# One loop turn for every two batches of a two-layer transformer kernel

## The edit

The loop's body is written out twice: eight phases, two batches, and three turns in place of six. The batch number that SyncE uses is now worked out from the turn. Phases and their order stay what they were, and the straight code ahead of the loop and behind it too.

```diff
-            with eng.Fori(1, NB - 1):
-                for n in range(4):
-                    run_phase(eng, 8 + n, n, tasks(n, True, True), library)
+            with eng.Fori(0, (NB - 2) // 2):
+                for n in range(8):
+                    run_phase(eng, 8 + n, n % 4, tasks(n % 4, True, True), library)
...
-            with sp.Fori(1, NB - 1) as b:
-                for n in range(4):
-                    group_phase(8 + n, n, True, True, b)
+            with sp.Fori(0, (NB - 2) // 2) as turn:
+                for n in range(8):
+                    group_phase(8 + n, n % 4, True, True, 2 * turn + (1 + n // 4))
```

## The computation

```python
x = x + attn_a(layernorm(x))   # 16 heads that share one q and k of 16 dims, causal
x = x + ffn(layernorm(x))      # silu(gate) * up -> down, FP4 blocks of 16
x = x + attn_b(layernorm(x))   # 16 heads, latent q and kv, rope, causal
x = x + ffn(layernorm(x))
```

## Where the time went without the edit

| | before |
|---|---|
| median of 3 runs | 4375.03 us (4372.15 to 4386.27) |
| the profiled execution's own time | 4370.12 us |
| its span | 4368.4 us |
| PE, DVE, POOL, ACT busy | 76%, 63%, 40%, 35% of the span |
| mean granted PE clock | 0.876 of full speed |
| instructions | 59116 |
| instruction queues (q8, q14) | 2.85 MB and 1.16 MB, 0.3% and 0.1% of 16 engines |
| store of batch 0, of batch 5 issued at | 915.4 us, 3540.4 us |

### Its profile

How to read it: one execution, slowest core, us unless ns; L and a number is a source line. 1 busy time by engine, 2 the same in 40 slices (tenths; PEclk the granted TensorE clock), 3 DMA queues, 4 the chain that set the end, 5 groups by cost and what they waited for, 6 DMA issues and landing times.

```text
span 4368.4 us, 59116 instructions
## 1 busy us (share of the span) xinstructions
PE 3327.2 (76%) x21180; PEld 1750.2 (40%) x21180; DVE 2758.8 (63%) x6518; ACT 1538.8 (35%) x3108; POOL 1743.3 (40%) x2542
## 2 busy tenths in 40 slices
PE   5558887778768887688776887678886778778876
PEld 3323443444434444354343443344443344434324
DVE  6844584856749566584656747486583856749437
ACT  2214333333323433233333333333333333333342
POOL 2621262633526244361543515354262633526216
PEclk8779888898979988899888998889897899879987
DMA  1022101121020210202102111112101121020210
GB/s 61 1 61 65 37 3 37 35 66 37 3 71 1 66 37 3 71 3 64 37 9 66 39 40 27 38 34 66 37 3 37 35 66 37 3 70 1 72 23 10
DMA packets 96908, 160.62 MB, mean 37 GB/s; under 512 B 13904, under 2 KB 33232, under 8 KB 95568
## 3 DMA queue, kind: packets, MB, share of 16 engines
q1 hardware_dynamic: 94704, 155.76, 13.9%
q10 hardware_dynamic: 1888, 0.84, 0.1%
HBM read 81.05 MB, written 58.72 MB: 32 GB/s over the span
## 4 chain that ended last, share of the span: by engine, by line
PE 34%; DVE 27%; POOL 14%; issue 12%; ACT 6%; DMA 5%; SPq 1%; POOLq 0%; ACTq 0%; DVEq 0%; another core or an unknown queue 0%
DVE NM L1480 7%; POOL HQ L756 4%; PE PS L1003 3%; PE PS L814 3%; PE PS L849 3%; DMA BIG<-content_parts_d 3%; PE PS L850 3%; PE PS L1138 3%; PE PS L1076 2%; POOL SC L750 2%; PE PS L944 2%; DVE ST L1386 2%; PE PS L1135 2%; PE PS L878 2%; POOL SC L706 1%
## 5 line engine op out<-in xcount | busy, mean ns | idle before, releaser
L1214 ACT ACTIVATE BIG<-PS 128x512 f32<-128x512 f32 (+3 forms) x1536 | 703.8, 489 | 1014.5 <-PE PS L850 1011.8
L1480 DVE TENSOR_REDUCE NM<-PS 128x1 f32<-128x512 f32 (+3 forms) x1536 | 798.7, 546 | 120.0 <-PE PS L835 87.6
L832 PE MATMUL PS<-BIG 128*128 128x512 f16 (+3 forms) x1536 | 487.5, 351 | 314.8 <-DVE NM L1480 225.4
L849 PE MATMUL PS<-BIG 128*128 128x512 f16 (+3 forms) x1536 | 524.7, 348 | 112.3 <-ACT BIG L1214 40.0
L1003 PE MATMUL PS<-WGU_hi,SC 128*128 128x352 f16 x2048 | 491.7, 332 | 57.8 <-DVE SC L1587 42.5
L680 POOL TENSOR_SCALAR_AFFINE_SELECT BIG<-BIG 128x512 f32<-128x512 f32 x256 | 178.7, 698 | 872.4 <-ACT BIG L1214 872.0
L850 PE MATMUL PS<-QX,KX 128*128 128x512 f16 (+3 forms) x1536 | 520.7, 346 | 0.0
L706 POOL TENSOR_TENSOR SC<-SC 128x512 f32<-128x512 f32 x128 | 161.9, 1264 | 767.8 <-DVE SC L1648 767.8
L832 PEld LDWEIGHTS PS<-BIG 128*128 128x128 f16 x1536 | 150.7, 100 | 578.2 <-DVE NM L1480 430.9
L814 PE MATMUL PS<-BIG,VB 128*32 128x512 f32 (+3 forms) x3072 | 359.8, 544 | 20.3 <-POOL BIG L680 20.2
L750 POOL TENSOR_TENSOR SC<-SC 128x352 f16<-128x352 f32 x256 | 238.2, 930 | 335.8 <-DVE SC L1424 325.4
(11 more groups left out here) (213 smaller groups left out, 6020.7 us busy)
## 6 DMA issues: line engine op xcount, KB each, us to landing
BIG<-rope_parts_d SPq DMA_DIRECT2D x192, 256.0 KB, 3.9
rope_parts_d<-SC SPq DMA_DIRECT2D x128, 256.0 KB, 2.4
BIG<-content_parts_d SPq DMA_DIRECT2D x128, 128.0 KB, 5.4
XU<-n_L_attn_a_hidden_states SPq DMA_DIRECT2D x8, 1024.0 KB, 6.4
content_parts_d<-SC SPq DMA_DIRECT2D x64, 128.0 KB, 2.6
XV<-XU SPq DMA_DIRECT2D x8, 1024.0 KB, 5.4
out_y<-XV SPq DMA_DIRECT2D x8, 1024.0 KB, 4.5
content_parts_d<-CLQ SPq DMA_DIRECT2D x32, 128.0 KB, 2.6
```

Source lines behind the costliest of these rows:

```text
L832: last = mm(o[:, 0:w], q[:, s, qt * P:(qt + 1) * P], kk[:, s, k0:k1], start=True, stop=not diagonal)
L849: mm(o[:, 0:q1 - q0], kk[:, s, kt * P:(kt + 1) * P], q[:, s, q0:q1], start=True, stop=False)
L1214: ac.activation(PT[:, n % 2, s, 0:q1 - q0], ring(u, kind)[:, 0:q1 - q0], ACT.Exp, scale=SCALE_B).then_inc(e_done, 1)
L1480: ve.tensor_reduce(out, o[:, 0:k1 - k0], AX.X, ALU.max, negate=True).then_inc(m_done, 1)
```

## Forecast, written ahead of the run

The boundary between turns, where every engine stands still, was taken to be on the path that sets the end; 4375 us less 15 us, between 11 us (idle time) and 19 us (turns), gave 4360 us, 4349 to 4370 us in 8 of 10 cases.

## Measured

The kernel needs nearly the same time, 0.24% less.

The kernel after takes 4361.92 us (median of 14 runs, 4355.7 to 4369.85), the one before 4372.82 us beside it (14 runs, 4361.01 to 4386.27). The ratio is 0.9976, with a 95% interval of 0.9965 to 0.9988: 10.9 us, or 0.25%, less by the medians.

The account below looks back on a forecast made before the run.

Parts of the forecast that it names:

- the boundary between turns is on the path: Between a turn's last phase and the next turn's first, all engines stand still, so the cost there sets the end.
- the jump itself is the excess: At the jump back, the next instructions are not at hand: 9.7 us idle each against 5.9 us at the loop's entry.
- the idle time of TensorE tells the whole: At turn starts, PE's idle time gives the saving: 3.8 us for each jump removed, 11 us for three.
- The size: Three jumps of five removed at turn ends save between 11 and 19 us, taken as 15 us.
- second bound: From mark to mark, the first turn takes 518.8 us, the others 525.0 us; three jumps give 3 x 6.2 = 19 us.
- first bound: PE's idle time at turn starts: 9.7 - 5.9 = 3.8 us saved per jump, 11 us for three.
- the likeliest class, faster by over 0.3%: Whole kernel ends below 4362 us; chance 0.57.
- it could end slower: New code late inside phases or costing clock: one us lost in each of 24 looped phases gives 4399 us; slower 0.05.

## Looking back

### Why the prediction was right, and where its sum was too large

The main cause of the outcome is the jump back at the end of a turn, on TensorE and on ScalarE. At the end of a turn all engines have drained. After a jump back TensorE starts 9 to 11 us after its last work, and ScalarE, where it was seen to start late by itself, 9.5 to 11 us after its own. If the next phase simply follows in the code, TensorE starts after 5 to 7 us, and ScalarE is in time for TensorE's data. The change removes three of five such jumps and gains 10.9 us, 3.6 us each; with the loop gone on all engines, five jumps removed gained 18.5 us, 3.7 us each.

- *That the boundary between turns is on the path, and that the jump itself is the excess.* Right. At the three places where a jump was removed, TensorE's idle time ahead of the first matmul of a turn went from a mean of 10.0 to 5.7 us; at the two that keep theirs it was 9.2 us before and 10.8 us after. SyncE's release came 4.8 to 5.2 us after the phase's last write at the jumps of both kernels, and 4.6 to 5.9 us after it where one was removed, so the excess isn't in the release.
- *That the idle time of TensorE tells the whole.* Incomplete, and it didn't show in the sum. With TensorE's loop alone changed, its idle time fell as in the full change, but only 2.6 us were gained, with an interval that includes no gain at all (ratio 0.9981 to 1.0006): ScalarE, still jumping, delivered its first copy after 9.5 to 11.0 us of idle time, and TensorE waited 1.7 to 2.6 us for that. With the four others changed and TensorE not, nothing was gained either (ratio 1.0004). With TensorE and ScalarE changed, all of it came (0.9977). Late starts of several engines lie beside one another, and taking one away uncovers the next.
- *The size: between 11 us, from TensorE's idle time, and 19 us, from the turns, taken as 15.* The step that failed is the second bound. It took the whole difference between the first turn of the kernel before, 518.8 us, and the mean of the five others, 525.0 us, as the price of a jump. By phases those 6.2 us are 3.8 us in the first phase, right behind the jump, 0.4 us in the second, -1.0 us in the third and 3.0 us in the fourth, which begins about 400 us after the jump. The fourth phase has two lengths, and they go with the granted clock: 118.5 us at 0.89, 121.5 us at 0.85 (rows behind this list). So at most 3.8 us of the 6.2 us belong to the jump, and the first bound, three times 3.8 us, was the right one: 3.6 us each was measured. The gain is 0.25% and not the 0.34% that was forecast, and by the ratio the likeliest class, faster by over 0.3%, was missed. That 4361.92 us lies so near the forecast of 4360 us is in part luck: the kernel before took 4372.82 us beside the change and not the 4375.03 us that the sum started from, so the gain was 4.1 us too large and the time only 1.9 us off.
- *That it could end slower because longer code comes late inside the phases.* It didn't: with all six batches written out, 24 phases of straight code on every engine where the loop's body had four, the kernel took 4352.1 us, the least of all.

The fourth phase in the first two turns of the kernel before, in the windows view (the stretch and its length, busy time and instructions of TensorE, its weight loads, VectorE, ScalarE and GpSimd, granted clock, DMA share, GB/s):

```profile
1133.28:1251.76 118.48, 88.80 (x627) 47.44 (x627) 65.75 (x165) 47.53 (x96) 50.25 (x76) 0.89 0.11 29
1659.79:1781.29 121.50, 93.08 (x627) 49.59 (x627) 65.78 (x164) 47.63 (x96) 50.26 (x76) 0.85 0.11 29
```

What happens inside the jump is seen, but not isolated. The DMA view of the 10.1 us between the last write of AO (the attention's output, with which a phase ends) and the first matmul at the first jump of the kernel before shows both instruction queues moving code:

```profile
DMA packets 458, 0.81 MB, mean 80 GB/s; under 512 B 97, under 2 KB 97, under 8 KB 450
## 3 DMA queue, kind: packets, MB, share of 16 engines
q1 hardware_dynamic: 450, 0.72, 41.9%
q8 instruction: 2, 0.03, 2.6%
q14 instruction: 6, 0.05, 1.6%
```

The same view at the loop's entry (5.0 us, before the jump-free first turn) shows none:

```profile
DMA packets 329, 0.55 MB, mean 110 GB/s; under 512 B 60, under 2 KB 60, under 8 KB 329
## 3 DMA queue, kind: packets, MB, share of 16 engines
q1 hardware_dynamic: 329, 0.55, 61.4%
```

In the kernel after, the gap at the jump that is left has two and five packets of code, and the gap inside the turn, where the jump was, has one. With the loops of the four other engines changed and TensorE's not, a gap where only TensorE jumps has a packet of q8 alone:

```profile
DMA packets 495, 0.80 MB, mean 87 GB/s; under 512 B 112, under 2 KB 112, under 8 KB 494
## 3 DMA queue, kind: packets, MB, share of 16 engines
q1 hardware_dynamic: 494, 0.78, 45.1%
q8 instruction: 1, 0.02, 1.1%
```

So q8 follows TensorE's jump and q14 those of the others. The traces' records of single packets and of SyncE's release say more, over the seven profiled executions of the six kernels and the 49 starts of batches 1 to 7 in them. At the 18 starts after a jump of TensorE, one or two packets of q8 come between the release and the first matmul, which starts 3.6 to 5.6 us after the release, and 1.4 to 1.6 us after the last of these packets has ended (2.1 us once). At the 31 other starts no packet of q8 lies there, and the matmul follows the release by 0.1 to 0.5 us. The loop's last branch, which is reached and not taken, is among these. SyncE, with some 120 instructions recorded for a batch, issues its first transfer 0.5 to 0.6 us after its release where it jumps, and 0.1 to 0.2 us after it where it doesn't. That the target of a long loop's jump has to be loaded and waited for, and that this is the price of the jump, fits all of these rows; no run here changed the loading alone, so it stays an inference.

The Trainium skill's page "Advanced Engine Details and Errata", section "Control Flow Timing", gives a compare-and-branch as about 108 ns; by that figure alone three jumps would be worth an estimated 0.3 us, and the runs here show 10.9. The same page's section "ISA Cache" says that TensorE holds 128 KB of instructions in lines of 16 KB or 256 instructions, which is 2048 by estimate. A turn of the kernel before has 2641 matmuls and 2641 weight loads on TensorE, so by that size the start of the turn is gone when the jump comes. The trace agrees in that code is moved in the gap, and in the line: every packet of q8 is 16384 bytes, and a batch in the kernels before, after and without a loop has 20 to 23 of them.

### What to carry to other kernels

Where all engines drain at the end of a loop's turn, a jump back can cost some us each time; here 3.6 us in a turn of 525 us, 0.7% of it, of which a doubled body gave back three of five jumps. Count jumps before unrolling, and compare the loop's entry with its jump in one trace: the same instruction, waiting for the release at one and for "issue" at the other. The packets of the instruction queues inside the gap tell whose code is coming. A late start of one engine hides those behind it, so take the whole set of engines, or test them one by one, and measure the size on the idle time at the boundary and not on the length of whole turns.

### What the runs showed of the hardware that was not expected

A jump isn't always equally dear: after one, TensorE's first matmul came 8.8 to 10.6 us after the last write of AO in the kernel before. Counted from SyncE's release, over all runs, it came 5.5 to 5.6 us later at the three starts where two packets of q8, the queue of TensorE's code, lay in between, and 3.6 to 4.6 us later at the fifteen with one. A batch's first phase took 180.2 to 184.2 us after a jump and 176.2 to 180.3 us without one in the kernels before, after and without a loop. TensorE's and ScalarE's lateness lie beside each other: of the 10.9 us, TensorE's loop alone gave 2.6 us and the four others, ScalarE's among them, 1.0 us, by medians whose ratios (0.9993 and 1.0004) both have intervals that include no gain. And the same phase of the same code has lengths that differ by about 2.8 us (108.3 and 111.1 us) with the granted clock of that phase, 0.89 or 0.85, in one and the same execution.
